# Mixture-of-experts visits: blocks picked by a matrix of zeros and ones, rows added to the output by indirect DMA

**Profile.** The page is one execution under the profiler, slowest core; times in us unless marked ns, Lnnn a source line. Parts: engine busy times, 40 slices in busy tenths (PEclk is TensorE's granted clock), DMA queues, the critical chain, the costliest instruction groups (busy, mean ns, idle before and its releaser), DMA issues. The chain is left out here.

```text
span 1769.8 us, 34769 instructions
## 1 busy us (share of the span) xinstructions
PE 1553.7 (88%) x13890; PEld 883.5 (50%) x13890; DVE 988.5 (56%) x1806; ACT 1048.3 (59%) x1651; POOL 587.7 (33%) x273
## 2 busy tenths in 40 slices
PE   5899999999999999998799969999992587877782
PEld 3455555555555555554455534444442576766661
DVE  5655555555555555553444443388505487766674
ACT  3688888888888888887023312278602465555550
POOL 0555555555555555553000002300004211223234
PEclk8999999999999999999875579999995799999896
DMA  2111222224111111110300020000103698987774
GB/s 119 55 43 49 59 75 91 97 85 161 44 49 44 43 46 47 43 37 1 155 1 1 0 95 0 1 1 1 49 0 142 268 346 332 353 315 292 298 268 137
DMA packets 50816, 187.55 MB, mean 106 GB/s; under 512 B 5600, under 2 KB 13920, under 8 KB 41312
## 3 DMA queue, kind: packets, MB, share of 16 engines
q1 hardware_dynamic: 43776, 129.75, 20.5%
q0 software_dynamic: 6880, 55.58, 8.4%
HBM read 163.81 MB, written 21.50 MB: 105 GB/s over the span
## 5 line engine op out<-in xcount | busy, mean ns | idle before, releaser
L345 ACT ACTIVATE probs<-ps 128x1024 f32<-128x1024 f32 x512 | 495.9, 1025 | 123.9 <-PE ps L474 123.9
L366 POOL TENSOR_TENSOR krstd<-kvar,neg_half 128x16 f32<-128x16 f32 x128 | 417.7, 3264 | 392.8 <-DVE kvar L381 392.8
L489 PE MATMUL ps<-probs,v 128*17 128x256 f32 x4096 | 245.7, 380 | 0.0
L1302 PE MATMUL ps<-mo_blockT,mo_w_hi 128*128 128x128 f16 x992 | 186.5, 231 | 62.9 <-DVE mo_w_lo L1180 60.6
L448 PE MATMUL ps<-w_hi,ctx_hi 128*128 128x512 f16 x512 | 195.3, 381 | 5.3 <-DVE ctx_lo L372 2.8
L450 PE MATMUL ps<-w_hi,ctx_lo 128*128 128x512 f16 x512 | 194.0, 379 | 0.0
L449 PE MATMUL ps<-w_lo,ctx_hi 128*128 128x512 f16 x512 | 194.0, 379 | 0.0
L1303 PE MATMUL ps<-mo_blockT,mo_w_hi 128*128 128x128 f16 x992 | 186.5, 231 | 0.0
L1304 PE MATMUL ps<-mo_blockT,mo_w_lo 128*128 128x128 f16 x992 | 186.3, 231 | 0.0
L474 PE MATMUL ps<-q,kT 64*128 64x256 f16 x2048 | 157.3, 272 | 4.9 <-ACT probs L345 4.7
L489 PEld LDWEIGHTS ps<-probs,v 128*17 128x17 f32 x4096 | 107.1, 97 | 103.6 <-DVE v L392 25.1
(11 more groups left out here) (224 smaller groups left out, 2608.5 us busy)
## 6 DMA issues: line engine op xcount, KB each, us to landing
ctx_raw<-in_ctx SPq DMA_DIRECT2D x128, 256.0 KB, 2.6
mo_w_raw<-in_experts SPq DMA_DIRECT2D x16, 2048.0 KB, 8.6
mo_w_raw<-in_experts SPq DMA_DIRECT2D x16, 1024.0 KB, 10.7
mo_block<-token_rows SPq DMA_DIRECT2D x31, 256.0 KB, 9.3
expert_rows<-mo_y SPq DMA_DIRECT2D x31, 256.0 KB
token_rows<-zeros SPq DMA_DIRECT2D x6, 1024.0 KB, 5.3
ga_wq<-in_ffn_wq SPq DMA_DIRECT2D x1, 4096.0 KB, 16.1
ga_wo<-in_ffn_wo SPq DMA_DIRECT2D x1, 4096.0 KB, 12.1
```

Of the source, the lines that this page charges most:

```text
L345: act.activation(r.probs[:, (n % 2) * GROUPS + g, :], score_ps[g % 2].rearrange("p a b -> p (a b)"), ACT.Exp, scale=XD ** -0.5).then_inc(e ...
L366: pool.tensor_tensor(r.krstd[:, :], r.kvar[:, :], m.neg_half[:, 0:SH], ALU.pow).then_inc(krstd_done, 1)
L489: last = pe.matmul(acc[g // 2][32 * k:32 * k + VW, (g % 2) * S:(g % 2 + 1) * S], r.v[:, n % VRING, g * GH + k, :], r.probs[:, (n % 2) * GR ...
L1302: pe.matmul(out, w_hi, x_hi[:, c * P:(c + 1) * P], start=c == 0, stop=False)
```

**Starting point.**

| what | value |
|---|---|
| median of 3 runs | 1772.54 us |
| the profiled execution | 1771.57 us, span 1769.8 us |
| mean granted clock of TensorE | 0.919 of full speed |
| TensorE busy over the span | 1553.7 us |
| VectorE, ScalarE, GpSimd busy | 988.5, 1048.3, 587.7 us |
| the mixture's first instruction | 1329.8 us |

**Computes.**

```python
x = x + o @ wo
h = _rms(x, ff_ln_w)
logits = h @ wg                                  # 512 tokens x 16 experts
topv, topi = jax.lax.top_k(logits, 4)
gate = jax.nn.softmax(topv, -1)
weights = jnp.zeros_like(logits).at[bidx, sidx, topi].set(gate)
a = silu(einsum('bsd,edh->bseh', h, w1)) * einsum('bsd,edh->bseh', h, w3)
y = einsum('bseh,ehd->bsed', a, w2)              # 16 experts of 512 x 512 matrices
moe = einsum('bsed,bse->bsd', y, weights)
return x + moe
```

**Patch.** The DRAM tensors for the blocks and for y, their zeroing and the sixteen scatters and gathers are gone. VectorE writes for each visit a 512 x 128 matrix `pick` of zeros and ones (token t stands at place p of the block), in float16. TensorE multiplies the token rows with it, which gives the turned block in two PSUM banks, and multiplies `pick` with a small table of token numbers and gates, which gives each row's token and gate (`about`). ScalarE scales y by the gate as it copies it out of PSUM, and GpSimd adds the 128 rows to the output with one indirect DMA. The output holds x from the start, put there by five plain stores; it has 128 spare rows for the empty places. The routing for the extra blocks is computed in five pieces, one behind each of visits 0 to 4. The splits of visit 0's w1 and w3, and the low parts of the token rows, come ahead of the routing, and the sum of the two halves of x moves from VectorE to GpSimd.

```diff
@@ SyncE
-            for v in range(-3, VISITS + 1):
...
-                    if v == -3:
-                        sp.wait_ge(scattered, 16 * QT * TOPK)
...
-                    sp.dma_start(r.block[(v + 3) % 2][:, :], m.rows[(v + 3) * P:(v + 4) * P, :]).then_inc(block_in[(v + 3) % 2], 16)
...
-                    sp.dma_start(m.y_rows[(v - 1) * P:v * P, :], r.y[(v - 1) % 2][:, :]).then_inc(y_out[(v - 1) % 2], 16)
...
+            for i in range(QT):
+                sp.wait_ge(base_ready, i + 1)
+                sp.dma_start(d["out"][i * P:(i + 1) * P, :], m.x[:, i, :]).then_inc(base_stored, 16)
+            sp.dma_start(d["out"][TOK:TOK + P, :], m.x[:, 0, :]).then_inc(base_stored, 16)
+            for v in range(2, NEXP):
+                sp.wait_ge(hi13_done, 2 * (v - 1))
+                sp.wait_ge(lo13_done, 2 * (v - 1))
+                sp.dma_start(r.w13_raw[v % 2][:, :], d["experts13"][v * P:(v + 1) * P, :]).then_inc(w13_in[v % 2], 16)
+                sp.wait_ge(hi2_done, v - 1)
+                sp.wait_ge(lo2_done, v - 1)
+                sp.dma_start(r.w2_raw[v % 2][:, :], d["experts2"][v * P:(v + 1) * P, :]).then_inc(w2_in[v % 2], 16)
+            sp.wait_ge(added, 16 * VISITS)
@@ GpSimd
+            def add_rows(v):
+                pool.wait_ge(y_ready, v + 1)
+                pool.wait_ge(about_ready, v + 1)
+                if v == 0:
+                    pool.wait_ge(base_stored, 16 * (QT + 1))
+                else:
+                    pool.wait_ge(added, 16 * v)
+                pool.indirect_dma_start(d["out"][:, :], bass.IndirectOffsetOnAxis(ap=r.y_row[:, v:v + 1], axis=0),
+                                        r.y[v % 2][:, :], None, compute_op=ALU.add).then_inc(added, 16)
...
+            for i in range(QT):
+                pool.tensor_tensor(m.x[:, i, :], m.x[:, i, :], m.x1[:, i, :], ALU.add).then_inc(base_ready, 1)
             split_hi2(0)
...
-            for i in range(QT):
-                for k in range(TOPK):
-                    pool.indirect_dma_start(m.rows[:, :], bass.IndirectOffsetOnAxis(ap=r.row_at[:, i * TOPK + k:i * TOPK + k + 1], axis=0),
-                                            r.h_rows[:, i, :], None).then_inc(scattered, 16)
             for v in visits:
...
                 if 1 <= v + 1 < VISITS:
                     split_hi2(v + 1)
...
-                    pool.indirect_dma_start(r.picked[:, n * E:(n + 1) * E], None, m.y_rows[:, :],
-                                            bass.IndirectOffsetOnAxis(ap=r.row_at[:, n:n + 1], axis=0)).then_inc(picked[i], 16)
+                if valid(v - 1):
+                    add_rows(v - 1)
+            add_rows(VISITS - 1)
@@ ScalarE
-                act.activation(r.blockT[v % 2][:, :], ps[:, 6 + v % 2, :].bitcast(F16), ACT.Copy).then_inc(block_ready, 1)
+                act.activation(r.blockT[v % 2][:, :], ps[:, 6:8, :].rearrange("p b f -> p (b f)"), ACT.Copy).then_inc(block_ready, 1)
...
                 act.wait_ge(down_done, v + 1)
+                act.wait_ge(about_ready, v + 1)
                 if v >= 2:
-                    act.wait_ge(y_out[v % 2], 16 * (v // 2))
-                act.activation(r.y[v % 2][:, :], ps[:, 4 + v % 2, :], ACT.Copy).then_inc(y_ready, 1)
+                    act.wait_ge(added, 16 * (v - 1))
+                act.activation(r.y[v % 2][:, :], ps[:, 4 + v % 2, :], ACT.Copy, scale=r.y_gate[:, v:v + 1]).then_inc(y_ready, 1)
@@ VectorE
+            def mark_pairs(v):
+                for i in range(QT):
+                    last = dve.tensor_scalar(r.pick[v % 3][:, i, :], r.place16[:, :], r.at[:, i, v:v + 1], None, ALU.is_equal)
+                last.then_inc(pick_ready, 1)
+
+            def read_about(v):
+                dve.wait_ge(about_in_psum, v + 1)
+                dve.tensor_scalar(r.y_row[:, v:v + 1], ps[:, 6, 0:1], r.spare[:, 0:1], float(2 * TOK), ALU.min, ALU.add)
+                dve.tensor_scalar(r.y_gate[:, v:v + 1], ps[:, 6, 1:2], 1.0 / (GATE_SCALE * W_SCALE), None, ALU.mult).then_inc(about_ready, 1)
...
+            then(dve.scalar_tensor_tensor(r.at[:, :, 0:NEXP], ranks, 1.0, r.chosen[:, :, :], ALU.add, ALU.mult))
+            mark_pairs(0)
+            dve.tensor_copy(r.ranks[:, :], ps[:, 5, 0:(QT + 1) * NEXP]).then_inc(ranks_read, 1)
+            gates_of_experts()
             for v in visits:
                 if valid(v):
+                    read_about(v)
                     gated_lo(v)
                 if valid(v + 1):
                     split_lo2(v + 1)
-                if valid(v + 2):
+                if 1 <= v + 2 < VISITS:
                     split_lo13(v + 2, 0)
                 if valid(v + 1):
                     gated(v + 1)
-                if valid(v + 2):
+                if valid(v + 3):
+                    mark_pairs(v + 3)
+                if 1 <= v + 2 < VISITS:
                     split_lo13(v + 2, 1)
+                if 0 <= v < len(extra_blocks):
+                    extra_blocks[v]()
@@ TensorE
-            def turn(v):
-                pe.wait_ge(block_in[v % 2], 16 * (v // 2 + 1))
...
-                for k in range(2 * EC):
-                    last = pe.transpose(out[:, k * P:(k + 1) * P], r.block[v % 2][:, k * P:(k + 1) * P], m.ident16[:, :])
+            def gather(v):
+                pe.wait_ge(pick_ready, v + 1)
+                if v >= 1:
+                    pe.wait_ge(block_ready, v)
+                if v >= 2:
+                    pe.wait_ge(about_ready, v - 1)
+                for k in range(2 * EC):
+                    out = ps[:, 6 + k // EC, (k % EC) * P:(k % EC + 1) * P]
+                    for i in range(QT):
+                        last = pe.matmul(out, r.h_rows[:, i, k * P:(k + 1) * P], r.pick[v % 3][:, i, :], start=i == 0, stop=i == QT - 1)
+                last.then_inc(gathered, 1)
+
+            def about(v):
+                pe.wait_ge(meta_ready, 1 if v < NEXP else 2)
+                pe.wait_ge(block_ready, min(v + 2, VISITS))
+                for i in range(QT):
+                    pick = r.pick[v % 3][:, i, :]
+                    pe.matmul(ps[:, 6, 0:2], pick, r.meta[:, i, v, 0:2], start=i == 0, stop=False, skip_group_check=True)
+                    last = pe.matmul(ps[:, 6, 1:2], pick, r.meta[:, i, v, 2:3], start=False, stop=i == QT - 1, skip_group_check=True)
+                last.then_inc(about_in_psum, 1)
...
             for v in visits:
                 if valid(v + 1):
                     up(v + 1)
                 if valid(v + 2):
-                    turn(v + 2)
+                    gather(v + 2)
                 if valid(v):
                     down(v)
+                if valid(v + 1):
+                    about(v + 1)
```

More of the change, by code:

```diff
@@ L312, in _ @@
                         sp.dma_start(dst, src).then_inc(done, 16)
[L313 to L318, removed]
         @block.scalar
@@ L1067, in _ @@
                                pattern=[[1, NEXP], [-1, NEXP]], channel_multiplier=0).then_inc(consts_ready, 1)
+            own.mark(pool.iota(r.place[:, :], pattern=[[1, P]], base=1, channel_multiplier=0, allow_small_or_imprecise_dtypes=True))
+            own.mark(pool.iota(r.token_at[:, :], pattern=[[P, QT]], base=-2 * TOK, channel_multiplier=1, allow_small_or_imprecise_dtypes=True))
+            pool.iota(r.spare[:, :], pattern=[[0, 1]], base=-TOK, channel_multiplier=1, allow_small_or_imprecise_dtypes=True).then_inc(consts_ready, 1)
+            pool.iota(r.part_base[:, :], pattern=[[P, VISITS - NEXP]], base=NEXP * P - 1, channel_multiplier=0,
+                      allow_small_or_imprecise_dtypes=True).then_inc(consts_ready, 1)
             own.wait(pool)
             pool.tensor_copy(r.before16[:, :], r.before[:, :]).then_inc(consts_ready, 1)
+            pool.tensor_copy(r.place16[:, :], r.place[:, :]).then_inc(consts_ready, 1)
+            pool.tensor_copy(r.meta[:, :, :, 0], spread(r.token_at[:, :], 2, VISITS)).then_inc(consts_ready, 1)
             pool.memset(r.ones16[:, :], 1.0).then_inc(consts_ready, 1)
@@ L1099, in _, with split_hi13 @@
                     split_hi2(v + 1)
[L1100 to L1107, removed]
-                    pool.indirect_dma_start(r.picked[:, n * E:(n + 1) * E], None, m.y_rows[:, :],
-                                            bass.IndirectOffsetOnAxis(ap=r.row_at[:, n:n + 1], axis=0)).then_inc(picked[i], 16)
+                if valid(v - 1):
+                    add_rows(v - 1)
+            add_rows(VISITS - 1)
         @block.scalar
         def _(act):
[L1113 to L1119, removed]
+            def split_hi13(v, k):
+                if k == 0:
+                    w13_landed(act, v)
+                if v >= 2:
+                    act.wait_ge(gate_done if k == 0 else up_done, v - 1)
+                at = slice(k * MAT, (k + 1) * MAT)
+                act.activation(r.w13_hi[v % 2][:, at], r.w13_raw[v % 2][:, at], ACT.Copy, scale=W_SCALE).then_inc(hi13_done, 1)
             def store_block(v):
-                act.wait_ge(turned, v + 1)
```

(139 more changed lines are left out.)

39 lines of the change are left out of this document (11 added, 28 removed).

**Outcome.** The kernel now needs 2.2% less time.

The changed kernel takes 1733.64 us (median of 4 runs, 1732.98 to 1739.31) against 1772.91 us before: the ratio is 0.9779, 95% interval 0.9766 to 0.9792. That is 39 us or 2.2% less. The forecast was 1731 us.

The account below looks back on a forecast made before the run. It took serial DRAM round trips ahead of and behind the visits as removable, and a 12.3 us VectorE-GpSimd ring as pacing the extra visits: 1772.5 - 32 - 28 + 14 + 5 = 1731 us, range 1711 to 1751.

Parts of the forecast that it names:

- The visits start 32 us earlier: Ahead of the visits: a rank-to-place operation, marks, matmuls and one copy (4 to 5 us) replace scatters and reload; 32 us less.
- The way out is 28 us shorter: Behind the last y: one indirect add, 1 us issue and 3 to 4 us landing, replaces 33.6 us; 28 us less.
- The extra visits cost 14 us: Fifteen extra visits: four marks (0.6 to 1.0 us) and perhaps 0.3 us of reading lengthen each; about 14 us more.
- the ring: Extra visits: GpSimd's weight issues and w2 split follow VectorE's splits, VectorE waits 4.4 us for GpSimd; 12.3 us a visit.
- The first sixteen visits cost 5 us: First sixteen visits: added matmuls bring TensorE from 8.7 near 10.5 us a visit; 0.3 us each allowed, 5 us in all.
- The way to slower, adds that hold up GpSimd: Visits: adding DMA queues behind 3 MB of weights, GpSimd waits, 14.5 us a visit; about 1807 us; slower had chance 0.06.

**Why the prediction was right, and which of its terms were not.**

The main cause of the 39 us is that two serial stretches in which TensorE has little to do became short (it was busy for 12.1 of 56.4 us in the first and 13.3 of 48.1 us in the second). From the mixture's start to the copy of the first block it took 56.4 us and now takes 29.2 us. From the copy of the last block to the end it took 48.1 us and now takes 23.0 us. The visits between the two copies grew from 335.5 to 347.6 us. With the new way in but the old gathers and sums at the end, the kernel took 1763.68 us, with a way in of 29.3 us and a way out of 46.7 us; so the removed round trips through DRAM are the gain, each for its own stretch, and not the traffic taken out of the visits. Of the 27 us at the front that kernel kept only some 10 us, as its visits took 18 us longer than before. The new way out with the old way in was not run.

That the forecast of 1731 us came within 3 us of 1733.64 us is in part luck. The blocks came 24.7 us earlier and not 32, the end after the last y was 26.0 us shorter and not 28, and against that the extra visits cost 7.6 us and not 14.

- **The visits start 32 us earlier: mis-sized.** In the time of the trace the first block's copy came 24.7 us earlier (1361.4 for 1386.15), and 27 us counted from the mixture's start. The path from the ranks to the block's copy fell from 36.6 to 4.6 us, the 32 us forecast. What was missed stood ahead of the ranks, which came 4.8 us later after the mixture's start. Two splits of weights now stand ahead of the routing on VectorE, in a wait of 5.63 us that it had for the logits, and GpSimd forms the sums of x while VectorE makes the normalized rows. Four of VectorE's operations took 6.8 us beside it, a split 4.0 us and four more operations 4.2 us. With GpSimd's sums held back they took 4.4, 2.3 and 2.5 us, and the first block's copy came 4 us sooner after the mixture's start.
- **The way out is 28 us shorter: nearly right.** From the last y to the end it took 33.6 us before and 7.6 us after (1724.4 to 1732.0), 26.0 us less; counted from the copy of the last block it is 25.1 us less. The prediction put one add behind the last y, 1 us of issue and 3 to 4 us of landing, a price that no row before the change showed. An add ends about 5 us after its issue starts, and each add waits for the landing of the one before: the last y, ready at 1724.4, was issued at 1726.95. The chain that ended last holds three adds in a row.
- **The extra visits cost 14 us: right in the mechanism, too large.** The distance of two such visits went from 12.31 to 12.92 us, and from the copy of the sixteenth block to that of the last it took 185.4 us before and 193.0 us after, 7.6 us more. The four marks take 0.65 us of the ring (0.73 us of busy time, the last of it under the next operation) of VectorE and GpSimd; reading the row numbers and gates falls into VectorE's wait and cost nothing. The prediction had GpSimd's weight issues follow VectorE's splits alone. Before the change the trace names ScalarE's split as what GpSimd waited for last: it ended 0.02 us ahead of the issue, and VectorE's ended 0.77 us ahead of it. With the marks in, VectorE's split again ends 0.78 us ahead of the issue, and now the chain runs through it. With the marks moved to where VectorE waits for GpSimd the distance was 12.33 us and the kernel took 1725.35 us.
- **The first sixteen visits cost 5 us: the right size from wrong parts.** From the first block's copy to the sixteenth's it was 150.2 us before and 154.6 us after, +4.4 us. The forecast reasoned with TensorE near 10.5 us a visit. In fact TensorE does such a visit in 9.94 us (from 1450 to 1500 us the chain that ended last has its rows alone), and two terms that the sum did not have cancelled. The routing pieces and their collisions make four visits 12.0 us long, about 8 us; moved to later visits, they took the slow ones with them (five visits of 12.0 us). Against it, the change also reorders SyncE's loads, so that w2 of a visit is asked for ahead of w1/w3 of the next. With the old order put back alone the kernel took 1741.78 us, 8 us more, and the stretch of the first sixteen blocks 163.3 us against 154.6. Without these two terms the first sixteen visits would have cost some 5 us, an estimate (4.4 - 8.2 + 8.7) that no run tested. Nothing in the prediction spoke of the reordering, though the changed loop of SyncE has it.
- **The way to slower, adds that hold up GpSimd, did not come.** In the extra visits an add takes 8.6 us from issue to landing (median of 15), as it queues with the weights. The next add is issued 12.9 us after it, and GpSimd was idle for 4.9 us ahead of its next weight issue. In the first sixteen visits GpSimd did wait for adds to land (10.4 us in four waits from 1442 to 1502 us), but there TensorE set the pace.

Why the mixture starts at 1332.2 instead of 1329.8 us stays open. Of these 2.4 us, 0.5 stood at 843 us, and 1.7 came between 855.5 and 862.6 us, where both kernels have the same instructions: TensorE's granted clock there was 0.50 from 855 to 860 us and 0.72 from 860 to 865 us, where it was 0.64 and 1.00 before. In the six profiled executions of changed kernels the start lay between 1331.9 and 1335.9 us, in the one of before at 1329.8 us, and no experiment was aimed at it.

**What to carry to other kernels.**

Price a round trip through DRAM by the stretch in which nothing else can run, from the last value that it needs to the first matmul that uses it, and not by its bytes. Small new operations cost nothing where an engine waits and their whole length where it does not: four marks of 0.65 us cost 15 visits 0.5 us each on average, and moving them a few lines was worth 8 us. Read every reordering in a diff as a change of its own: the order of two weight loads on one queue was worth as much as all the marks.

**What the runs showed of the hardware beyond the expected.**

VectorE and GpSimd hold each other up for whole instructions. Timeline of the changed kernel, one of the visits of 12.0 us:

```profile
1401.14 2.40 DVE L1199 TENSOR_SCALAR mo_pick<-mo_place,mo_at 128x128 f16<-128x128 f16 x4
...
1401.18 1.96 POOL L1040 TENSOR_SCALAR mo_w_hi<-mo_w_raw 128x2048 f16<-128x2048 f32 x1 [6.07 <-PE ps L1365]
```

The same four marks take 0.73 us when GpSimd runs nothing beside them; here they end just after GpSimd's split of 1.96 us. In the visits after 1450 us each holds up the other in turn:

```profile
1468.43 2.28 DVE L1173 SCALAR_TENSOR_TENSOR mo_w_lo<-mo_w_raw,mo_w_hi 128x2048 f16<-128x2048 f32 x1
...
1470.82 2.18 DVE L1195 TENSOR_TENSOR mo_a_lo<-mo_a,mo_a_hi 128x512 f16<-128x512 f32 x1
...
1469.10 3.37 POOL L1040 TENSOR_SCALAR mo_w_hi<-mo_w_raw 128x2048 f16<-128x2048 f32 x1 [2.60 <-PE ps L1365]
```

GpSimd's split starts inside VectorE's and takes 3.37 us instead of 1.96, ending 1.8 us after VectorE's; VectorE's subtraction, 0.68 us elsewhere, then takes 2.18 us and ends 0.5 us after GpSimd's split. Nobody waited on a semaphore for these microseconds: they lie within the operations' own busy time. The Trainium skill, page "SBUF — State Buffer", section "SBUF: two separate sides", says that the pair of ports shared by VectorE and GpSimd is an exclusive lock: a VectorE operation in a two-port mode, or one with two inputs in SBUF beside a GpSimd operation that reads SBUF, holds it for the whole instruction or waits for the whole of GpSimd's. The trace agrees: 2.40 - 0.73 is 1.67 us, nearly the whole of the 1.96 us split, and the run with GpSimd's sums held back gave VectorE its 4.4 us for the four `mo_h`.

An indirect add of 128 rows of 2 KB to DRAM landed a median of 4.6 us after its issue with the queues nearly empty, and 8.6 us with weights ahead of it, where the plain store of the last rows of y before the change took 2.0 us in the chain that ended last.
